# Paired 64-column passes, a split start and more banks in a one-core Mamba block kernel

**Profile.** The page is one execution under the profiler, slowest core; times in us unless marked ns, Lnnn a source line. Parts: engine busy times, 40 slices in busy tenths (PEclk is TensorE's granted clock), DMA queues, the critical chain, the costliest instruction groups (busy, mean ns, idle before and its releaser), DMA issues.

```text
span 1233.6 us, 24547 instructions
## 1 busy us (share of the span) xinstructions
PE 1069.9 (87%) x9544; PEld 594.7 (48%) x9544; DVE 881.1 (71%) x886; ACT 793.0 (64%) x1523; POOL 1003.0 (81%) x909
## 2 busy tenths in 40 slices
PE   1404899999899989999999999999999999999853
PEld 1301454555555555555555555555555455555432
DVE  6213688887887878787878887787878777778501
ACT  0003777767977687677876787669767776678321
POOL 0560798998899889988999989988998899999802
PEclk9755898999999999999999999999999999999966
DMA  7020211111102030302021110203030202020000
GB/s 220 13 38 2 103 64 41 68 38 37 68 16 100 2 104 3 113 1 91 16 74 40 63 41 28 88 2 103 3 114 1 103 3 88 27 90 14 11 1 10
DMA packets 32189, 63.04 MB, mean 51 GB/s; under 512 B 6429, under 2 KB 14730, under 8 KB 31946
## 3 DMA queue, kind: packets, MB, share of 16 engines
q1 hardware_dynamic: 30794, 59.89, 14.9%
q0 software_dynamic: 1280, 1.58, 0.9%
HBM read 58.71 MB, written 2.75 MB: 50 GB/s over the span
## 4 chain that ended last, share of the span: by engine, by line
PE 51%; POOL 23%; ACT 10%; DVE 7%; issue 6%; DMA 1%; SPq 1%; ACTq 0%; POOLq 0%; DVEq 0%
PE ps L850 16%; PE ps L836 15%; POOL hring L491 13%; PE ps L782 4%; PE ps L741 3%; PE ps L802 3%; ACT decay L657 3%; PE ps L770 3%; DVE hring L1012 2%; PE ps L736 2%; PE ps L751 2%; PE ps L720 1%; DVE xc L1001 1%; POOL tok L367 1%; PE ps L757 1%
## 5 line engine op out<-in xcount | busy, mean ns | idle before, releaser
L1012 DVE TENSOR_TENSOR_SCAN hring<-decay,ps 128x768 f32<-128x768 f32 x384 | 658.8, 1744 | 143.1 <-PE ps L836 141.6
L491 POOL TENSOR_TENSOR hring<-hring,crep 128x768 f32<-128x768 f32 x384 | 692.4, 1820 | 54.8 <-DVE hring L1012 52.8
L657 ACT ACTIVATE decay<-dt,a_neg 128x382 f32<-128x382 f32 x768 | 414.2, 605 | 0.6 <-DVE hring L1012 0.3
L836 PE MATMUL ps<-diagB,dtuT 64*128 64x128 f32 x4608 | 378.2, 292 | 18.1 <-DVE hring L1012 17.3
L836 PEld LDWEIGHTS ps<-diagB,dtuT 64*128 64x128 f32 x4608 | 302.7, 189 | 176.4 <-issue 109.3
L850 PE MATMUL ps<-hring,ident 64*64 64x384 f32 x3072 | 338.8, 511 | 7.8 <-ACT yhalf L670 3.1
L850 PEld LDWEIGHTS ps<-hring,ident 64*64 64x64 f32 x3072 | 82.7, 132 | 63.8 <-POOL hring L491 10.3
L1037 DVE TENSOR_TENSOR hh<-ps,hh 128x384 f32<-128x384 f32 (+1 forms) x48 | 21.8, 454 | 102.9 <-PE ps L782 70.0
L741 PE MATMUL ps<-x1T,w_in 96*128 96x396 f32 x96 | 48.2, 593 | 38.0 <-DVE xc L1001 37.1
L670 ACT ACTIVATE yhalf<-ps 128x384 f32<-128x384 f32 x96 | 41.7, 486 | 59.7 <-PE ps L850 59.2
L413 POOL TENSOR_TENSOR one_e<-one_e,dtu 128x384 f32<-128x384 f32 x48 | 48.2, 1004 | 38.3 <-ACT one_e L645 38.3
(11 more groups left out here) (120 smaller groups left out, 1049.8 us busy)
## 6 DMA issues: line engine op xcount, KB each, us to landing
crep<-c_rows SPq DMA_DIRECT2D x128, 384.0 KB, 3.6
decay<-in_x_pad SPq DMA_DIRECT2D x2, 1024.0 KB, 7.4
crep<-in_patches SPq DMA_DIRECT2D x1, 2048.0 KB, 9.7
out<-hh SPq DMA_DIRECT2D x16, 96.0 KB, 2.5
c_rows<-xdbl SPq DMA_DIRECT2D x64, 6.0 KB
out<-hh SPq DMA_DIRECT2D x16, 48.0 KB, 2.4
w_in<-in_w_in SPq DMA_DIRECT2D x1, 576.0 KB
w_fc<-in_w_fc SPq DMA_DIRECT2D x2, 288.0 KB
```

The costliest lines, as they stand in the source:

```text
L491: g.tensor_tensor(h, h, crep[:, i, :], ALU.mult).then_inc(S["prodd"], 1)
L657: ins = a(dst[:, :, n, 0:L - 1], src, ACT.Exp, scale=a_neg[:, dr, c, 2 * i + n:2 * i + n + 1])
L836: ins = mm(bank[:, :, p, :], dtuT[rows, (UNITS * k + u) % 2, p, :], diagB[rows, dr, p, 2 * i * SPAN:(2 * i + 2) * SPAN], start=True, stop= ...
L1012: v.tensor_tensor_scan(hring[:, Q % HRING, :][:, way], decay[:, Q % DECAYS, dr:dr + PHASE][:, way], filled[:, way], 0.0, ALU.mult, ALU.add ...
```

**Starting point.**

| what | value |
| --- | --- |
| time, median of 3 executions (1236.71 to 1246.06) | 1238.64 us |
| profiled execution, its own time / span | 1235.38 us / 1233.6 us |
| busy over the span: PE, DVE, ACT, POOL | 1069.9, 881.1, 793.0, 1003.0 us |
| 725 to 870 us: PE, DVE, ACT, POOL busy; granted clock | 140.75, 117.46, 109.39, 132.60 of 145 us; 0.99 |
| granted clock of PE, 60 to 120 us | 0.50 |
| granted clock of PE, 1160 to 1200 / 1200 to 1234 us | 0.71 / 0.60 |
| L770 (the `Y` passes), whole span | 192 instructions, 61.5 us busy |
| walk of the tree of the last block, POOL, then transpose of its result | 1217.56 to 1224.53 us, 1224.66 us |

**Computes.**

```python
h = patches @ proj_w.T + proj_b + pos_emb             # (16, 64, 192)
p = rosa(x_txt)                                       # per text token: the longest earlier match of its suffix
t = where(p == -1, 0, emb[clip(p, 0)])                # (16, 128, 192): two gathers, one after the other
h = concatenate([h, t], axis=1)

u = layernorm(h); a = layer_norm(u, g1, b1)
xh, z = split(a @ in_proj_w.T)                        # 384 channels each
for dr in (forward, backward):
    xc = silu(causal_conv1d(xh, 4 taps))
    dt_r, B, C = split(xc @ x_proj_w.T)
    dt = softplus(dt_r @ dt_proj_w.T + dt_proj_b)
    s_t = exp(dt * A) * s_{t-1} + (dt * xc) * B       # 16 states per channel, along the 192 tokens
    y = sum_n(s * C) + xc * Dskip                     # times silu(z)
v = (y_forward + y_backward) @ out_proj_w.T + u
m = gelu(layer_norm(v, g2, b2) @ fc1_w.T + fc1_b) @ fc2_w.T + fc2_b + v
h = h + m
h = h + fff(layernorm(h))                             # a tree of 21 nodes walked by the sign of 21 logits
```

**Modification.** Four things are changed.

- `Y` passes (64 output columns of PE each): both halves are issued in one phase, by turns; `by_token` likewise puts its loop over the two sequences inside that over the terms.
- The start: text is loaded, matched and gathered for the first four sequences, then for the twelve others. The row gathers of the twelve go into block 0, one in every second phase, their mask to phase 28. Weights are loaded in two groups behind the first token numbers; patches and patch products of later images come behind the first convolutions.
- Banks: block 0's convolutions read banks 6, 2 and 1; the last block's tail uses banks 0, 1 and 2 beside bank 7.
- The last block's tree walk is on DVE; the others stay on POOL.

```diff
-    "Y0": ((37, 39), 40), "D1": ((41,), 41), "U0": ((43,), 43), "Y1": ((44, 46), 47),
+    "Y0": ((39,), 40), "D1": ((41,), 41), "U0": ((43,), 43), "Y1": ((46,), 47),
-    "Z1": ((0, 0), 2), "BTB": ((2,), (3, 4)), "Y2": ((5, 5), 6), ...
+    "Z1": ((0, 0), 2), "BTB": ((2,), (3, 4)), "Y2": ((5,), 6), ...
+ROWS_HI, MASK_HI = tuple(range(1, 25, 2)), 28
...
+        LAST = {"OUTP1": 0, "NORM_T1": 1, "FC1_1": 2, "FC1_2": 3, "FC2_1": 0, "FFF_T1": 1, "FFF_OUT1": 2}
+        def bank_at(k, n):
+            return LAST.get(n, bank_of(n)) if k == BLOCKS - 1 else bank_of(n)
+        def conv_bank(k, c):
+            return 6 if k else (6, 2, 1)[c]
...
 # SyncE
+            text(0, FIRST, "txt_lo")
+            for dst, name in ((jrow, "c_jrow"), (ident[:, :], "c_ident"), (boff[:, :], "c_boff")):
+                sp.dma_start(dst, A[name]).then_inc(S["txt_lo"], 16)
+            for dst, name in ((w_tok, "w_tok"), (pos, "pos"), (tok_bias, "tok_bias")):
+                sp.dma_start(dst, A[name]).then_inc(S["img_lo"], 16)
+            images(0, 2, "img_lo")
+            text(FIRST, NSEQ, "txt_hi")
+            sp.wait_ge(S["ids_lo"], 16 * FIRST)
+            for dst, name in WFIRST:
+                sp.dma_start(dst, A[name]).then_inc(S["w_first"], 16)
+            images(2, BLOCKS, "img_hi")
             for dst, name in WLOADS:
...
 # GpSimd
+            pool.wait_ge(S["rosa_lo"], 1)
             for b in range(FIRST):
                 ids(b)
             pool.wait_ge(S["ids_lo"], 16 * FIRST)
...
             ln_power(0)
+            ln_power(1)
+            pool.wait_ge(S["rosa_hi"], 1)
             for b in range(FIRST, NSEQ):
                 ids(b)
-            pool.wait_ge(S["ids_hi"], 16 * (NSEQ - FIRST))
-            for b in range(FIRST, NSEQ):
-                rows(b)
...
+                    if k == 0 and q in ROWS_HI:
+                        if q == ROWS_HI[0]:
+                            pool.wait_ge(S["ids_hi"], 16 * (NSEQ - FIRST))
+                        rows(FIRST + ROWS_HI.index(q))
...
-                        if q in WALK_AT:
-                            walk(k - 1, WALK_AT.index(q))
+                        if q in WALK_AT and k < BLOCKS:
+                            walk(pool, k - 1, WALK_AT.index(q))
...
 # TensorE
                     for j, y in enumerate((c, CH)):
-                        ins = mm(ps[part * 64:part * 64 + 64, bank, 0:COLS], mask[:, :], yhalf[:, y, part, :],
-                                 start=(j == 0), stop=(j == 1), tile_position=(0, part * 64))
+                        for h in range(2):
+                            ins = mm(ps[h * 64:h * 64 + 64, bank, 0:COLS], mask[:, :], yhalf[:, y, h, :],
+                                     start=(j == 0), stop=(j == 1), tile_position=(0, h * 64))
...
-                for b in range(1 if t < PER else PER):
-                    for i, (x, w) in enumerate(terms):
+                for i, (x, w) in enumerate(terms):
+                    for b in range(1 if t < PER else PER):
...
+            pe.wait_ge(S["txt_lo"], 5 * 16)
+            keys(0, FIRST, "key_lo")
+            pe.wait_ge(S["img_lo"], 4 * 16)
+            images(0, 2)
+            keys(FIRST, NSEQ, "key_hi")
+            pe.wait_ge(S["w_first"], 16 * len(WFIRST))
...
+                    if k == -1 and q == PRE["XP"][0][0]:
+                        pe.wait_ge(S["img_hi"], 16)
+                        images(2, BLOCKS)
+                        pe.wait_ge(S["w_loaded"], 16 * len(WLOADS))
...
 # VectorE
+            keys(0, FIRST, "txt_lo", 5 * 16, "key_lo")
+            longest(0, FIRST, 1, "rosa_lo")
...
+            images(0, 2)
+            keys(FIRST, NSEQ, "txt_hi", 2 * 16, "key_hi")
...
             mask_text(0, FIRST)
...
             stats(0)
             stats(1)
-            dve.wait_ge(S["emb_hi"], 16 * (NSEQ - FIRST))
-            mask_text(FIRST, NSEQ)
-            dve.wait_ge(S["text_masked"], 2)
+            longest(FIRST, NSEQ, 2, "rosa_hi")
...
+                            if k == -1 and i == 1 and n != "H0":
+                                images(2 if n == "H1" else 4, 4 if n == "H1" else BLOCKS)
...
+                    if k == 0 and q == MASK_HI:
+                        dve.wait_ge(S["emb_hi"], 16 * (NSEQ - FIRST))
+                        mask_text(FIRST, NSEQ)
...
+                    if k == BLOCKS and q in WALK_AT:
+                        walk(dve, k - 1, WALK_AT.index(q))
```

More of the change, by code:

```diff
@@ L278, in by_part, with walk, step, level @@
             return x.rearrange("p (b j t) -> p b j t", b=PER, t=SPAN)
+        TREE_V = 16
+        def walk(eng, kk, part):
+            done = TREE_V * kk + (0, 4, 7)[part]
+            reached, coef = tree[:, 0, :, :], tree[:, 1, :, :]
+            def step(ins):
+                nonlocal done
+                done += 1
+                ins.then_inc(S["tree_v"], 1)
+                eng.wait_ge(S["tree_v"], done)
+            def level(n0, n1):
+                m = tree[:, 0:1, :, n0:n1].broadcast_to([128, 2, TILES, n1 - n0])
+                for off, go in ((1, go_l), (2, go_r)):
+                    ins = eng.tensor_tensor(tree[:, :, :, 2 * n0 + off:2 * n1 + off - 1:2], m, go[:, :, :, n0:n1],
+                                          ALU.mult)
+                step(ins)
+            if part == 0:
+                at_least(eng, *free(kk, "LOGITS"))
+                step(eng.tensor_scalar(go_r[:, 0, :, :], logit[:, :, :], 0.0, None, ALU.is_gt))
+                eng.tensor_tensor(go_r[:, 1, :, :], go_r[:, 0, :, :], act_l[:, :, :], ALU.mult)
+                step(eng.tensor_scalar(go_l[:, 0, :, :], go_r[:, 0, :, :], -1.0, 1.0, ALU.mult, ALU.add))
+                step(eng.tensor_tensor(go_l[:, 1, :, :], go_l[:, 0, :, :], act_l[:, :, :], ALU.mult))
+                at_least(eng, *full(kk - 1, "COEF_T"))
+                level(0, 1)
+            elif part == 1:
+                level(1, 3)
+                level(3, 7)
+                level(7, 10)
+            else:
+                add = lambda x, y: eng.tensor_tensor(x, x, y, ALU.add)
+                part = go_l[:, 0, :, 10:12]
+                eng.tensor_tensor(part, reached[:, :, 10:12], reached[:, :, 12:14], ALU.add)
+                step(add(reached[:, :, 20:21], reached[:, :, 14:15]))
+                step(add(part[:, :, 0:1], part[:, :, 1:2]))
+                step(add(reached[:, :, 20:21], part[:, :, 0:1]))
+                x = go_r[:, 0, :, :]
+                step(eng.tensor_tensor(x[:, :, 10:21], reached[:, :, 10:21], act_l[:, :, 10:21], ALU.mult))
+                step(add(x[:, :, 10:15], x[:, :, 15:20]))
+                add(x[:, :, 14:15], x[:, :, 20:21])
+                step(add(x[:, :, 10:12], x[:, :, 12:14]))
+                eng.tensor_scalar(x[:, :, 20:21], act_l[:, :, 20:21], 5.0, None, ALU.mult)
+                step(add(x[:, :, 10:11], x[:, :, 11:12]))
+                step(add(x[:, :, 10:11], x[:, :, 14:15]))
+                step(add(coef[:, :, 20:21], x[:, :, 10:11]))
+                add(coef[:, :, 20:21], x[:, :, 20:21]).then_inc(S["coef_ready"], 1)
@@ L302, in _, with text, images @@
             xpad = A["x_pad"]
[L303 to L313, removed]
+            def text(b0, b1, done):
+                for dst, at, step in ((shifted, 0, 1), (plain, LTXT, 0)):
+                    sp.dma_start(dst.rearrange("p (b i) -> p b i", b=NSEQ)[:, b0:b1, :].bitcast(I32),
+                                 bass.AP(xpad.tensor, 2 * LTXT * b0 + at, [[step, 128], [2 * LTXT, b1 - b0], [1, LTXT]]))\
+                        .then_inc(S[done], 16)
+            def images(k0, k1, done):
+                sp.dma_start(patches[:, :, k0 * 128:k1 * 128], A["patches"][:, :, k0 * 128:k1 * 128]).then_inc(S[done], 16)
+            text(0, FIRST, "txt_lo")
[9 more added lines that the diff above has]
+            images(2, BLOCKS, "img_hi")
             for dst, name in WLOADS:
@@ L437, in add_rows @@
                 g.tensor_tensor(x, x, h0[:, kk * TILES * DIM:(kk + 1) * TILES * DIM], ALU.add).then_inc(S["res_h"], 1)
[L439 to L483, removed]
@@ L511, in _ @@
                             soft(k + ahead, j, step)
-                    if q == POWER_AT and 0 < k + 2 < BLOCKS:
+                    if k == 0 and q in ROWS_HI:
+                        if q == ROWS_HI[0]:
+                            pool.wait_ge(S["ids_hi"], 16 * (NSEQ - FIRST))
+                        rows(FIRST + ROWS_HI.index(q))
+                    if q == POWER_AT and 1 < k + 2 < BLOCKS:
                         ln_power(k + 2)
@@ L565, in take @@
                     half = int(n[-1])
-                    a(pT[:, half, :], post_bank[0:HALF, :], ACT.Identity, scale=gains[:, 2, half:half + 1],
+                    a(pT[:, half, :], src[0:HALF, :], ACT.Identity, scale=gains[:, 2, half:half + 1],
                       bias=gains[:, 3, half:half + 1]).then_inc(done, 1)
+                    if half and k == BLOCKS - 1:
+                        nc.scalar.preload_act_table_set("gelu_and_others")
```

(121 more changed lines are left out.)

60 lines of the change are left out of this document (24 added, 36 removed), and 2 rows, old and new, of the table POST.

**Estimate beforehand.** The prediction took TensorE to pace the steady blocks, GpSimd close behind, between a serial start and a serial tail: 1238.6 - 48 (start, net) - 15 (blocks) - 9 (tail) = about 1166 us, range 1146 to 1190.

**After the run.** New time over old: 0.952, so faster.

The changed kernel takes 1180.44 us, the median of four executions (1177.11 to 1182.26), beside 1237.68 us for the kernel before on the same chip: a ratio of 0.952, with a 95% interval of 0.9473 to 0.9567. The span of the profiled execution went from 1233.6 to 1180.5 us.

What follows compares the result with a forecast made beforehand.

Steps and rivals of the forecast that it cites:

- split start: Serial start: key work and text for four sequences first bring the first convolution forward; net 48 us less.
- separate banks: Start: separate banks take two L741 passes of 3.02 us out of the convolutions.
- moved images: Start: the images moved behind the convolutions give about 5 us of the gain back.
- term for block 0: Block 0: deferred gathers cost GpSimd some 12 us, but the block lacks a previous block's work; 2 us charged.
- step on the blocks: Blocks: Y passes by turns at 0.212 instead of 0.314 us per instruction lose about 20 us; 15 us counted.
- strongest way to the other side: Blocks: emptier passes let the granted clock fall to 0.5; some 13 us more per block, near 1265 us; slower: chance 0.02.
- The tail: Serial tail: 6 us from evictions and other waits for one bank, 3 us from VectorE's walk; net 9 us less.
- the 3 us forecast: Tail: the tree walk on VectorE saves 3 us of GpSimd's 7.

**Why the prediction was right, and where its steps were not.**

The forecast was 1166 us with a range of 1146 to 1190; 1180.44 us was measured, faster as forecast. The sum was 14 us too hopeful, and its terms were off in both directions; that it still lies in the range is partly luck, as the tail gave 6.9 us more than forecast where the start and above all the blocks gave less.

**The main cause of the gain is the split start.** With the start alone changed the kernel took 1198.01 us beside 1241.83 us for the kernel before, 44 of the whole change's 57 us. The forecast was net 48 us: the first convolution 49 us sooner, separate banks, and 2 us lost to gathers in block 0. The mechanism was right. The first convolution came at 49.3 instead of 91.3 us, 42 us sooner and not 49; I had left the first gathers as long as before. Their last ones took 5.21 and 7.98 us from issue to landing, where 3.19 and 3.74 us had stood on the chain before, and not for one reason. For the token numbers it is GpSimd's own instruction, 3.02 us instead of 0.94, while VectorE ran the key work of the twelve other sequences; other transfers are not behind it (0 to 1 GB/s from 17 to 24 us). For the embedding rows, weights and later images now load at the same time (267 GB/s from 24 to 36 us, against at most 108 GB/s while those gathers ran before). Both causes are argued from the overlap, not tested. The convolutions with separate banks, and a shorter way from them to the first scan, gave the rest of the 51.7 us by which the first scan came sooner (129.7 to 78.0 us). The 5 us charged for the moved images show as 0.30 us on the chain.

**The term for block 0 was mis-sized:** 2 us charged, 10.4 us measured. I had looked only at the gathers' time on GpSimd and not at the twelve masks that went with them into VectorE's stream. There the first mask took 8.04 us instead of 0.31 (8.00 and 7.98 us in two other kernels with the same start), because it did not finish until GpSimd's run of five instructions was through, and the next scan started 12.3 us after the one ahead of it. Units 1 and 2 of block 0 (a block is six units of eight phases), in which the gathers stand, grew by 4.3 us, and that was gone when GpSimd was given less other work; that the gathers are the cause is argued from this. Moving the masks to ScalarE gave about 4 us back (1176.22 us), within the intervals' overlap, and part of the wait came back on another VectorE instruction (4.35 us), so what they cost in the end is not settled.

**The step on the blocks failed.** I forecast 15 us, from "TensorE sets the pace" and from an average of 0.314 us per instruction of the Y passes. The Y passes did shrink by 22.3 us, as reckoned, yet the time from block 1 to the last scan rose by 4.1 us (911.5 to 915.6). Part of that rise is the clock of the traces and not the change: the kernel before had only 10.2 us of lower clock there, the changed kernel with its pairs undone 27.3 us, and against that one (917.2 us) the pairs gained 1.6 us. Four things were missed.

- The average mixed two shapes. Of a block's three Y passes Y2, both halves in one phase, already ran in 1.52 us; Y0 and Y1 took twice 1.50 us. So all that the Y passes saved lies in units 4 and 5 of a block, and none in units 0 and 1, where TensorE was busy without a gap. In unit 1 the new order in `by_token` (a pass of three terms, 1.57 to 1.20 us) showed at once: 19.8 to 19.5 us per block.
- The halves that went away had filled waits. Where the first half of Y0 and of Y1 had stood, TensorE now pauses for ScalarE's eviction before the logits (0.72 us in each of blocks 1 to 6) and, in two of them, for GpSimd's tree walk (1.82 us).
- In unit 4 of block 5 GpSimd is busy for 20.6 of 20.8 us. Taking the pairs out of the changed kernel cost 4.6 us from the first scan to the last; with GpSimd relieved of most of three passes per unit it cost 12.2 us.
- The granted clock fell to 0.50 in unit 4 or 5 in 20 of 24 blocks of the four traces with pairs and in none of 24 without. In block 5 a unit 5 with such a fall took 23.85 us against 22.18 without. This is the strongest way to the other side that I had named, in a smaller size. The clock fell without pairs too, in unit 3 (18 of 24 blocks, 10 of 24 with pairs); in all, the traces with pairs have 37 to 51 us of the lower clock from block 1 to the last scan, those without 10 to 31. That falls in units 4 and 5 come with the pairs is shown. Each of the 20 began shortly behind one of the two new pauses, so these pauses may be the cause, but that is argued: no run closed the pause of 0.72 us. Issuing the pairs twice left it open and did not end the falls behind it, and 11 of the 23 us of added work showed (1191.76 us).

**The tail was undersized:** 9 us forecast, 15.9 measured from the last scan on. Banks and walk give 11.5 us by two timed kernels (1198.01 without them, 1186.55 with). The walk's 7.0 us became 4.3 on VectorE, close to the 3 us forecast; the rest is TensorE not waiting for each eviction. The tail is another 3.1 us shorter in the trace with pairs than in that without. 1.3 us of it is the last Y2 pass, both halves in one phase either way: it took 2.77 us before and 2.85 with the pairs undone, at about 840 ns an instruction, and 1.52 in the changed kernel at 486, so that part is the clock (0.53 and 0.50 against 1.00) and not the order.

**What to carry to other kernels.**

An average over all calls of a line hides where they stand: look in which stretch the saving lies, and which engine is full in that stretch, before multiplying it by the count. Before a pass is moved away, ask which wait of its own engine it was filling. Work that is moved off a serial start into a full loop brings along its helpers (here masks, behind the gathers), and each of them meets the engines that are busy there. In this serial start, splitting the first block's share from the rest brought the first convolution 42 us sooner.

**What the runs showed of the hardware.**

Two 64-column products in different column halves ran side by side even when each half's two products were issued one half after the other: eight instructions took 1.52 us in the kernel before, and four of one half alone took 1.50. The Trainium skill, page "TensorEngine Tiling (Array Packing)", section "Theoretical Speedup", gives up to twice the speed where a dimension is 64 or less; the trace agrees, with 1.52 us for what took twice 1.50 us apart. With three products in each half the order counted: twelve instructions took 1.57 us one half after the other and 1.20 us by turns.

A VectorE instruction with a median of 0.308 us took 8.04 us while GpSimd ran five instructions in a row, and 4.90 us in the kernel where GpSimd had shorter passes. The place in the program was the same in both. On ScalarE the twelve masks took 4.24 us together.

Every fall of the granted clock between block 1 and the last scan, in all eight traces, began in or shortly behind a pause of TensorE of 0.7 to 2.6 us. The same pause often passed without one: that of 1.76 us ahead of unit 3 stood in 48 blocks, and the clock fell behind it in 28. In the one pair of units set side by side here such a fall cost 1.7 us (23.85 against 22.18 us).
